# The ring of gathered rows holds 8 quads instead of 16, and TensorE's loop is unrolled by 8

## What was changed

`ARING`, the number of slots of `ga`, goes from 16 to 8, in the buffer, in its semaphores, in GpSimd's wait for a free slot, and in TensorE's loops over quads 4 to 205, whose bodies are as long as the ring. ScalarE's loop keeps its first 16 steps outside it. TensorE's loop from step 206 on keeps 16 steps a pass.

```diff
--- before.py
+++ after.py
@@ -18,7 +18,7 @@
 QUAD = 2 * PAIR
 W = 64
 RING = 4
-ARING = 16
+ARING = 8
 EPS = 1e-5
 SHARES = 2
 BRING = 8
@@ -920,13 +920,13 @@
                     node_square(g)
                     node_root(g)
             with act.Else():
-                for s in range(ARING):
+                for s in range(2 * ARING):
                     if s == SHARE0 - 2:
                         act.wait_ge(ld_x[1], 16)
                     fast_step(s, s % RING, None, s % 4 if s >= 2 else None)
                 for n in range(2, NS):
                     act.wait_ge(ld_x[n], 16)
-                with act.Fori(ARING, SHARE1 - 7, 4) as s:
+                with act.Fori(2 * ARING, SHARE1 - 7, 4) as s:
                     for u in range(4):
                         fast_step(s + u, u, None, u)
                 for s in range(SHARE1 - 4, SHARE1):
```

## The computation

```python
nodes = node_state[edges].reshape(num_edges, -1)          # rows of x at src and at dst
gates = ssp(edge_state @ We1 + be1) @ We2 + be2
soft_cutoff = 1.0 - jax.nn.sigmoid(5.0 * (edges_distance - (CUTOFF - 1.5)))
gates = gates * soft_cutoff
h = ssp(nodes @ Wn1 + bn1) @ Wn2 + bn2
messages = h * gates
message_sum = jnp.zeros_like(node_state).at[edges[:, 1]].add(messages)
new_state = node_state + (ssp(message_sum @ Ws1 + bs1) @ Ws2 + bs2)
# then
x = _layernorm(x + new_state)
```

## Baseline

| what | value |
|---|---|
| time, median of 3 runs | 2007.11 us (2005.84 to 2008.12) |
| the profiled execution | 2006.22 us, its span 2004.3 us |
| TensorE busy | 1704.5 us (85%) |
| ScalarE busy | 1538.6 us (77%) |
| GpSimd busy | 1488.8 us (74%) |
| VectorE busy | 1315.4 us (66%) |
| chain that ended last | GpSimd 62%, issue 22%, TensorE 9% |
| first and last gather start | 6.6 us and 1970.0 us |

### Its profile

How to read it: one execution, slowest core, us unless ns; L and a number is a source line. 1 busy time by engine, 2 the same in 40 slices (tenths; PEclk the granted TensorE clock), 3 DMA queues, 4 the chain that set the end, 5 groups by cost and what they waited for, 6 DMA issues and landing times.

```text
span 2004.3 us, 54221 instructions
## 1 busy us (share of the span) xinstructions
PE 1704.5 (85%) x16249; PEld 1302.7 (65%) x16249; DVE 1315.4 (66%) x3512; ACT 1538.6 (77%) x3368; POOL 1488.8 (74%) x1572
## 2 busy tenths in 40 slices
PE   4699999889887777788888888988888988888987
PEld 3477777667666666666666666666666666666665
DVE  4578888677666666666656666666666666666665
ACT  2588888778777777777777877787878787887785
POOL 6777777777777777777777777777777777777772
PEclk7799999999999999999999999999999999999998
DMA  5433333333333332333332333333333332333231
GB/s 121 120 84 97 97 97 96 84 86 78 88 73 72 72 72 72 72 72 72 72 73 69 75 82 74 71 74 77 80 70 74 79 78 71 73 82 76 69 74 31
DMA packets 255905, 157.78 MB, mean 79 GB/s; under 512 B 44873, under 2 KB 226518, under 8 KB 255838
## 3 DMA queue, kind: packets, MB, share of 16 engines
q1 hardware_dynamic: 202124, 104.94, 18.0%
q0 software_dynamic: 50048, 51.35, 14.6%
q10 hardware_dynamic: 3666, 0.68, 0.3%
HBM read 146.94 MB, written 9.87 MB: 78 GB/s over the span
## 4 chain that ended last, share of the span: by engine, by line
POOL 62%; issue 22%; PE 9%; DVE 2%; ACT 2%; SPq 2%; DMA 1%; ACTq 1%; DVEq 1%; POOLq 0%
POOL ga L449 62%; PE ps L609 2%; PE ps L622 2%; SPq L331 1%; PE ps L626 1%; PE ps L571 1%; PE ps L561 1%; PE ps L639 1%; DVE hid L1076 1%; DVE hid L1080 0%; PE ps L563 0%; SPq L326 0%; DMA w_tab<-w_i 0%; PE ps L648 0%; SPq L317 0%
## 5 line engine op out<-in xcount | busy, mean ns | idle before, releaser
L449 POOL DMA_INDIRECT ga<-in_x_dram,srcT x1564 | 1487.8, 951 | 481.4 <-issue 475.4
L826 ACT ACTIVATE lg<-ps,bn1c 128x512 f32<-128x512 f32 x391 | 268.6, 687 | 293.1 <-PE ps L571 261.0
L622 PE MATMUL ps<-wn,hid 128*128 128x64 f32 x3128 | 437.1, 283 | 19.2 <-DVE hid L1080 16.0
L622 PEld LDWEIGHTS ps<-wn,hid 128*128 128x128 f32 x3128 | 382.7, 193 | 51.0 <-DVE hid L1080 24.5
L1076 DVE SCALAR_TENSOR_TENSOR hid<-ps,neg_b,lg 128x512 f32<-128x512 f32 x391 | 292.9, 749 | 184.9 <-ACT lg L841 176.2
L561 PE MATMUL ps<-ident,ea 128*128 128x128 f32 x782 | 170.7, 300 | 245.9 <-DMA ga<-in_x_dram,srcT 179.3
L818 ACT COPY xe<-ps 128x512 f32<-128x512 f32 x391 | 230.1, 588 | 133.3 <-PE ps L563 121.2
L561 PEld LDWEIGHTS ps<-ident,ea 128*128 128x128 f32 x782 | 79.2, 142 | 331.2 <-issue 317.1
L1113 DVE TENSOR_TENSOR acc<-acc,ps 64x64 f32 x782 | 171.7, 220 | 177.9 <-issue 169.0
L609 PE MATMUL ps<-xe,wn 64*128 64x256 f32 x1564 | 283.9, 441 | 0.0
L1068 DVE TENSOR_TENSOR oh<-ps,relT 128x256 f32<-128x256 f32 x391 | 164.8, 422 | 181.0 <-PE ps L639 175.8
(11 more groups left out here) (124 smaller groups left out, 1815.5 us busy)
## 6 DMA issues: line engine op xcount, KB each, us to landing
ea<-in_edge_attr_dram SPq DMA_DIRECT2D x195, 256.0 KB
ga<-in_x_dram,srcT POOLq DMA_INDIRECT x1564
bw<-b_tab SPq DMA_DIRECT2D x782, 32.0 KB
relb<-rel_tab SPq DMA_DIRECT2D x196, 64.0 KB
b_tab<-share SPq DMA_DIRECT2D x25, 250.0 KB
out_dram<-xs SPq DMA_DIRECT2D x25, 125.0 KB
xs<-in_x_dram SPq DMA_DIRECT2D x3, 750.0 KB
rows_i<-in_dst_dram SPq DMA_DIRECT2D x1, 768.0 KB
```

Source lines behind the costliest of these rows:

```text
L449: pool.indirect_dma_start(to[:, t % 2, t // 2, :], None, x, bass.IndirectOffsetOnAxis(ap=idx[:, t:t + 1], axis=0)).then_inc(done, 16)
L622: pe.matmul(hg[:, t * D:(t + 1) * D], hid[:, u % 2, t * P:(t + 1) * P], wn2[:, :], start=False, stop=False, skip_group_check=True)
L826: act.activation(lg[:, u % 2, 0:QUAD].rearrange("p (k e) -> p k e", k=2), z[:, :, 0:PAIR], ACT.Abs, bias=bn1c[:, 0:1]).then_inc(n_abs, 1)
```

## Timing with the edit

Change in run time: +0.37%.

The changed kernel took 2014.68 us (median of 8 runs, 2009.97 to 2015.77), the kernel before 2006.72 us (8 runs in all, 2005.23 to 2008.12). The ratio is 1.0037, 95% interval 1.0026 to 1.0048: 8.0 us slower, between 5 and 10 us. The profiled execution of the changed kernel took 2016.68 us, its span is 2014.8 us.

What follows compares the result with a forecast made beforehand. The prediction took GpSimd's back-to-back gathers, 5.0 us a quad, to bound the kernel. It added 7 us of early pauses and nothing for TensorE's loop: 2007.1 + 7 = 2014 us, 8 times in 10 between 2009 and 2018.

Steps and rivals of the forecast that it cites:

- A pause of GpSimd is never made up: GpSimd's row of gathers: any pause, even an early one, moves the end by its own length.
- The size of the pause: GpSimd's gathers before 160 us: pauses sum to the largest single lag, 5 to 9 us, entered as 7 us.
- the time of TensorE's tenth transposed quad: TensorE's start: tenth quad, needed by gathers of quad 17 (start 94.9 us), comes after 100 and by about 104 us.
- Where the pause is taken: GpSimd's early gathers: quad 17 is held up at least 5 us; all pauses come before 160 us.
- The way out that I named: Start-up: early loads land sooner, TensorE does quads 5 to 10 faster, lag shrinks to about 2 us, 2009 us total.
- The shorter loop of TensorE: Unroll of TensorE's loop, off the chain of waits once TensorE has caught up: no effect on the time.

## Review

### Why the prediction was right

The main cause: the kernel is as long as GpSimd's unbroken row of 1564 gathers at 1.25 us each, and a ring of 8 quads breaks that row once, at the start, because TensorE starts its quads late and slowly. In the trace of the changed kernel GpSimd stops for 10.1 us between 73 and 104 us, the last gather starts 10.4 us later and the span ends 10.5 us later. With an 8-slot wait put on quads 8 to 39 alone, buffer and loop as before, the kernel took 2010.28 us where before took 2002.76; with the 8-slot wait from quad 40 on alone it took 2002.91 us.

- A pause of GpSimd is never made up: right. Busy and issue time of the gathers are the same before and after, and the end keeps its distance of 34 us from the last gather. With 4 slots, 29.2 us of early pauses made the kernel 28.4 us slower.
- The Trainium skill, "DMA: Bandwidth & Descriptors", section "SWDGE vs HWDGE vs iDMA", says that for transfers issued from GpSimd a processor inside it computes the descriptors in software. By that rule the row of gathers is work of GpSimd and not waiting for data. The trace fits it and does not prove it: the median instruction is busy 947 ns, and from 60 to 70 us, where the transfer engines carry 134 GB/s, one takes 0.94 to 0.95 us as it does from 50 to 60 us at 72 GB/s. In this trace only the first 25 us have much longer ones, up to 1.93 us.
- The size of the pause, forecast as 5 to 9 us with 7 as the likeliest: near its upper end. The step that was low against the profiled execution is the time of TensorE's tenth transposed quad. Quad 17 needs it; I had it between 100 and 104 us from counts by 10 us and took the middle, while single instructions in the trace of before give 103.8 us, 9.5 us behind the gather's start at 94.3 us. That time is not fixed: with the 8-slot wait from quad 40 on alone, which leaves the start as it was, the tenth quad was done at 101.3 us on another chip. That the sum came out so near, 2014 against 2014.68 us, is partly luck: the median run lost 8.0 us and the profiled one 10.5. The tenth quad's transposes in the two traces (start, us), first before and then with the 8-slot wait from quad 40 on:

```profile
103.44 0.38 PE L563 MATMUL ps<-ident,ga 128*128 128x128 f32 x2
...
100.64 0.63 PE L564 MATMUL ps<-ident,ga 128*128 128x128 f32 x2
```

- Where the pause is taken: forecast as a lag that is largest at quad 17, with nothing after 160 us. It was taken in four parts, before quads 13, 14, 16 and 17, and nothing came after 104 us. Only the largest lag counts for the sum, as each part is taken off the later ones.
- The way out that I named, that TensorE would go faster while fewer gathers share the transfer engines, did not show. TensorE had transposed its tenth quad at 103.6 us with the change and at 103.8 us before (on another chip at 101.6 us with the 8-slot wait on quads 8 to 39, and at 101.3 us with that wait from quad 40 on alone), and the transfer engines carried 134, 128, 124 and 127 GB/s in the four 10 us stretches from 60 us on, where they had carried 132, 130, 129 and 141.
- The shorter loop of TensorE, priced at nothing: held. With 8 slots and the loop back at 16 steps the ratio to the kernel before was 1.0046 (1.0032 to 1.0060), against 1.0037 (1.0026 to 1.0048) with both parts. The two intervals leave room for a gain of some microseconds or a small cost of the short loop; the traces leave less, since the last gather is late by about the pauses in both: by 10.4 us for 10.1 us of pauses with the short loop, by 8.0 us for 8.7 us with the long one (1974.3 us, against 1966.3 us on the same chip in the kernel with the 8-slot wait from quad 40 on alone).
- Where TensorE's lateness comes from was in part shown too. From 50 to 104 us it is held up twice, by ScalarE's wait for the first of four large loads of x (7.4 us before, 5.5 us after) and by edge rows issued behind these loads (5.1 and 4.1 us). With 8 slots and three of the four loads issued later, between those of the edges' rows, the second stop and more than half of the pause went (4.1 us instead of 10.1 us), and the ratio fell to 1.0014 (1.0005 to 1.0023). The same move with 16 slots gave nothing that shows (1.0003, 0.9994 to 1.0012).

### What to carry to other kernels

Size a ring by the largest lead that its producer reaches, often in the start-up, and not by the steady state: here the consumer waits for the newest gathers once it has caught up, and still 8 slots were too few, because it starts 39 us after the producer (45.7 against 6.6 us) and is slow at first. The test needs only two columns of the trace of before, producer starts and consumer ends: slide one against the other by the number of slots, and the largest lag is the cost if the producer bounds the kernel and the consumer keeps its pace while the producer pauses, as it did here. It gave 9.6 us for 8 slots and 29.7 us for 4, where 10.1 and 29.2 us of pauses were measured. If the producer is the bound, a lag of the consumer is free until the ring is full and costs its full length from then on.

### What the runs showed of the hardware and the profile that was not expected

- The chain of waits misleads up to some 300 us. Of the kernel before it goes through TensorE and the engines that TensorE waits for until then, though GpSimd's row of gathers is unbroken (the chain's longest pieces in order of time: start, us, what; from the last piece of TensorE to the first of GpSimd that is long enough to be listed):

```profile
280.44 1.10 PE ps L622 x8
297.46 1.10 PE ps L622 x8
426.69 1.19 POOL ga L449
```

  Followed back from the end, the chain steps from GpSimd to TensorE at the gather of 305.33 us, where a transpose happens to end in the usual 0.30 us gap before it. A kernel with 16 slots in which three of the four large loads of x are issued later tested it: TensorE had done 48 transposes by 157 us instead of 46 by 160 us, and the time stayed.
- The loop of 8 steps left fewer instruction fetches: the page's instruction queue q8 has 22 packets (0.36 MB) in all kernels with it and 32 or 33 (0.52 or 0.54 MB) in those with the loop of 16. The Trainium skill, "Runtime: NRT & Kernel Launch", section "Instruction fetch mechanics", says that a taken branch to a page outside the loaded window must fetch it first. No run here shows such a fetch: from 215 to 505 us, where TensorE goes through the passes of its first loop, the queue moves nothing with either length. The kernel before has its additional packets around that first loop's first passes and behind its end (5, in the changed kernel none, from 150 to 210 us; 6 and 2 from 500 to 620 us; 10 and 8 from 990 to 1160 us), and no time was seen to hang on them.
- The changed kernel's runs spread more than those of before, 5.8 against 2.9 us. A start that had been hidden behind a deeper ring now reaches the end, and TensorE's start does differ between executions (its tenth quad was done at 103.8 us in one trace and at 101.3 us in another, on another chip, where GpSimd was not held up before it in either). That this is the reason was not tried: with the 8-slot wait on quads 8 to 39 alone five runs spread over 6.8 us, but with 4 slots, where the start costs most, four runs spread over 1.9 us.
